# Low parts of all weights made once in the first two encoder steps, kept in DRAM, and loaded in every later stage

**Profiler page.** One profiled execution on the slowest core, in us unless ns is written; L12 is line 12 of the kernel. 1 busy time (PEld: TensorE's weight loads), 2 busy tenths in 40 slices (PEclk: granted clock), 3 DMA queues, 4 the chain that ended last, 5 costly groups with the idle time before them and its releaser, 6 DMA issues.

```text
span 3496.2 us, 39400 instructions
## 1 busy us (share of the span) xinstructions
PE 2922.7 (84%) x12376; PEld 2376.3 (68%) x12376; DVE 1652.1 (47%) x1726; ACT 934.1 (27%) x1487; POOL 2052.0 (59%) x1657
## 2 busy tenths in 40 slices
PE   9999999999989898999888997766676899646356
PEld 7878878788877676877777786655555677534235
DVE  0130111120216654122755225878796888685953
ACT  3242113242012242103142201221123333232332
POOL 6434226444176477766467854578776667685641
PEclk9999999999999999999999998888889999878678
DMA  5323334323354434346434345444436333221110
GB/s 165 97 86 97 109 137 135 100 82 97 107 157 135 123 94 127 120 141 185 117 97 126 118 138 187 129 134 130 122 118 199 122 125 108 85 80 52 43 48 18
DMA packets 323217, 401.06 MB, mean 115 GB/s; under 512 B 23921, under 2 KB 172401, under 8 KB 322546
## 3 DMA queue, kind: packets, MB, share of 16 engines
q1 hardware_dynamic: 283776, 324.08, 31.1%
q10 hardware_dynamic: 38258, 74.86, 5.9%
q0 software_dynamic: 1024, 0.07, 0.1%
HBM read 315.03 MB, written 83.89 MB: 114 GB/s over the span
## 4 chain that ended last, share of the span: by engine, by line
issue 36%; POOL 32%; PE 14%; DVE 9%; DMA 4%; ACT 2%; SPq 2%; POOLq 1%; ACTq 0%; DVEq 0%
POOL w_lo L489 16%; POOL pv L517 5%; PE ps L1031 5%; PE ps L1032 4%; PE ps L1033 4%; POOL pv L521 4%; POOL a_lo L489 2%; DMA vv<-qkv_scratch 1%; POOL ao L523 1%; POOL rl L603 1%; POOL strength L538 1%; POOL rows L593 1%; DVE prod L1275 1%; DVE ww L1522 1%; DVE cc L1500 1%
## 5 line engine op out<-in xcount | busy, mean ns | idle before, releaser
L489 POOL TENSOR_TENSOR w_lo<-raw,w_hi 128x512 fp32r<-128x512 f32 x792 | 1129.1, 1435 | 1103.2 <-ACT w_hi L701 1102.2
L701 ACT ACTIVATE w_hi<-raw 128x512 fp32r<-128x512 f32 x792 | 491.0, 629 | 1767.7 <-PE ps L1033 1410.0
L1031 PE MATMUL ps<-w_hi,a_hi 128*128 128x512 f32 x1568 | 638.6, 407 | 178.7 <-POOL w_lo L489 139.8
L1031 PE MATMUL ps<-a_hi,w_hi 128*128 128x512 f32 x1456 | 603.6, 415 | 178.3 <-POOL w_lo L489 88.2
L1032 PE MATMUL ps<-w_lo,a_hi 128*128 128x512 f32 x1568 | 632.0, 403 | 0.0
L1033 PE MATMUL ps<-w_hi,a_lo 128*128 128x512 f32 x1568 | 630.4, 402 | 0.0
L1032 PE MATMUL ps<-a_lo,w_hi 128*128 128x512 f32 x1456 | 590.1, 405 | 0.0
L1033 PE MATMUL ps<-a_hi,w_lo 128*128 128x512 f32 x1456 | 588.6, 404 | 0.0
L1031 PEld LDWEIGHTS ps<-w_hi,a_hi 128*128 128x128 f32 x1568 | 308.5, 197 | 259.5 <-POOL w_lo L489 154.9
L1031 PEld LDWEIGHTS ps<-a_hi,w_hi 128*128 128x128 f32 x1456 | 288.3, 198 | 256.8 <-POOL w_lo L489 104.4
L1033 PEld LDWEIGHTS ps<-w_hi,a_lo 128*128 128x128 f32 x1568 | 307.3, 196 | 66.2
(11 more groups left out here) (126 smaller groups left out, 3072.5 us busy)
## 6 DMA issues: line engine op xcount, KB each, us to landing
raw<-enc_w SPq DMA_DIRECT2D x560, 256.0 KB, 2.7
qkv_scratch<-stage ACTq DMA_DIRECT2D x192, 256.0 KB, 2.3
qk<-qkv_scratch SPq DMA_DIRECT2D x128, 256.0 KB, 4.9
raw<-xs SPq DMA_DIRECT2D x96, 256.0 KB, 2.8
vv<-qkv_scratch SPq DMA_DIRECT2D x64, 256.0 KB, 5.2
att_scratch<-ao SPq DMA_DIRECT2D x64, 256.0 KB, 3.3
raw<-wo SPq DMA_DIRECT2D x64, 256.0 KB, 4.8
at_in<-att_scratch ACTq DMA_DIRECT2D x16, 1024.0 KB, 8.5
```

Source lines behind the costliest of these rows:

```text
L489: pool.tensor_tensor(lo, raw[:, j, 0:width], hi.bitcast(F32), ALU.subtract)\
L701: act.activation(dst, raw[:, j, 0:width], ACT.Identity).then_inc(hi_done, 1)
L1031: pe.matmul(out, lh, rh, start=start, stop=False)
```

**Old kernel.**

- median of 3 runs: 3499.68 us
- the profiled execution, its span: 3499.21 us, 3496.2 us
- TensorE busy: 2922.7 us (84%), 12376 matmuls
- VectorE busy: 1652.1 us (47%)
- GpSimd busy: 2052.0 us (59%)
- ScalarE busy: 934.1 us (27%)
- moved by DMA: 401.06 MB
- `w_lo` subtractions on GpSimd (L489): x792, 1129.1 us

**Computes.**

```
def enc(W1, b1, g, be, W2, b2):
    h = gelu(ln(x @ W1.T + b1, g, be))
    return (h @ W2.T + b2).reshape(B, N, D)
sr, si = enc(er_...), enc(ei_...)
qr, kr, vr = heads(sr @ Wq_r.T + bq_r), ...      # the same with si for qi, ki, vi
ar = einsum('bhnd,bhmd->bhnm', qr, kr) + einsum(..., qi, ki)
ai = einsum('bhnd,bhmd->bhnm', qi, kr) - einsum(..., qr, ki)
w = softmax(sqrt(ar**2 + ai**2 + 1e-8) * HD**-0.5)
out_r, out_i = einsum('bhnm,bhmd->bhnd', w, vr), ...
attn_r, attn_i = out_r @ Wo_r.T + bo_r, out_i @ Wo_i.T + bo_i
R = attn_r @ int_Wr[n] - attn_i @ int_Wi[n]      # for each n of 4
I = attn_r @ int_Wi[n] + attn_i @ int_Wr[n]
phase = arctan2(Ii * Rj - Ri * Ij, Ri * Rj + Ii * Ij)
f = cos(phase) * strength                        # strength: rows gathered from 4 tables by ids
sup_r, sup_i = einsum('bijd,bjd->bd', f, R), einsum(..., I), both over their common norm
mr, mi = sup_r @ meas_Mr.T - sup_i @ meas_Mi.T, sup_r @ meas_Mi.T + sup_i @ meas_Mr.T
z = gelu(ln(sqrt(mr**2 + mi**2) @ post_W.T + post_b))
h = relu(concat([z, r_x]) @ W_top1 + b_top1)
y = relu(h @ W_top2 + b_top2) @ W_top3
```

**Change tried.** In steps 0 and 1 each encoder weight's low part, made by GpSimd as before, is also stored to DRAM (`enc_lo`, 140 chunks a step, 256 KB each). In the same two steps the 76 late chunks (wo, int_w, top1, post_w, top2) are loaded, rounded, subtracted and stored to `late_lo` through two small buffers of their own, 38 a step, one after each quad of ring chunks and ten near the step's end. From step 2 on no weight is subtracted: ScalarE issues a load of the stored low part into `w_lo` just before it rounds the high part, once TensorE has used the slot; SyncE's raw loads wait for `hi_done` in place of `lo_done`; TensorE waits for `hi_done` and `lo_loaded`. GpSimd still subtracts for the chunks of xs. Its other work stays in the same order. Nothing is changed on VectorE. The diff's core:

```diff
@@ -67,6 +67,12 @@
 RAW_MIX0 = STEPS * RAW_STEP
 USE_MIX0 = STEPS * USE_STEP
 TAIL0 = HALVES * RAW_MIX
+LOWS_E0 = 2 * RAW_STEP
+LOWS_E1 = LOWS_E0 + 2 * KX
+USE_ROUNDS = USE_STEP // RING
+EARLY = 2 * KD + 8 * N + (KD + KX) + 3 * KD + 4
+EARLY_STEP = EARLY // 2
+EARLY_QUADS = 28
...
+        pre_raw = place("pre_raw", [P, 2, 512], F32, q0)
+        pre_hi = place("pre_hi", [P, 2, 512], F32R, q0 + 4 * KB)
+        pre_lo = place("pre_lo", [P, 2, 512], F32R, q0 + 8 * KB)
...
         ri = nc.dram_tensor("ri_scratch", [HALVES, N, 2, BT, P, D], F32).ap()
+        enc_lo = nc.dram_tensor("enc_lo_scratch", [2, USE_STEP, P, 512], F32).ap()
...
@@ -233,6 +249,25 @@
         bank = lambda s, b: ps[:, 4 * s + b, :]
         block = ctx.enter_context(nc.Block())
+        WO_AT, INT_AT, TOP1_AT = 0, 2 * KD, 2 * KD + 8 * N
+        POST_AT, TOP2_AT = TOP1_AT + KD + KX, TOP1_AT + KD + KX + 3 * KD
+        def early_item(i):
+            if i < INT_AT:
+                return wo[i // KD, i % KD], 512
+            if i < TOP1_AT:
+                i -= INT_AT
+                return int_w[i // 8, i // 4 % 2, i % 4], 512
+            if i < POST_AT:
+                return top1[i - TOP1_AT], 512
+            if i < TOP2_AT:
+                i -= POST_AT
+                return post_w[i // KD, i % KD], 512
...
+            def reload(chunk, j, src, lows, cols_=512):
+                sp.wait_ge(hi_done, chunk - (RING - 1))
+                sp.wait_ge(lo_done, lows)
+                sp.dma_start(raw[:, j, 0:cols_], src).then_inc(raw_loaded[j], 16)
+            def store_lo(t, chunk, use, j):
+                sp.wait_ge(lo_done, chunk + (RING + 1))
+                sp.dma_start(enc_lo[t, use], w_lo[:, j, :].bitcast(F32)).then_inc(lo_stored[j], 16)
+            def early_store(i):
+                sp.wait_ge(pre_lo_done, i + 1)
+                width = early_item(i)[1]
+                sp.dma_start(late_lo[i, :, 0:width], pre_lo[:, i % 2, 0:width].bitcast(F32))\
+                    .then_inc(pre_stored[i % 2], 16)
+            def early_load(i):
+                if i >= 2:
+                    early_store(i - 2)
+                src, width = early_item(i)
+                sp.dma_start(pre_raw[:, i % 2, 0:width], src).then_inc(pre_loaded[i % 2], 16)
...
+            QUADS = (USE_STEP - KX) // RING
+            def last_lows(t):
+                for j in range(RING):
+                    store_lo(t, (t + 1) * RAW_STEP - RING + j, USE_STEP - RING + j, j)
+            def first_start(t):
+                c0 = t * RAW_STEP
+                for q in range(KX // 2):
+                    for j in range(RING):
+                        k, c = 2 * q + j // 2, c0 + RING * q + j
+                        load(c, j, xs[0, k] if j % 2 == 0 else enc_w[t, k])
+                        if q and j % 2:
+                            store_lo(t, c - RING, k - 2, (k - 2) % RING)
+                        elif t and q == 0 and j == RING - 1:
+                            last_lows(t - 1)
+            def first_quads(t, first, last):
+                c0 = t * RAW_STEP + 2 * KX
+                for q in range(first, last):
+                    for j in range(RING):
+                        load(c0 + q * RING + j, j, enc_w[t, q * RING + (KX + j)])
+                        store_lo(t, c0 + q * RING + (j - RING), q * RING + (KX + j - RING), j)
+            def first_quad(t):
+                c0 = t * RAW_STEP + 2 * KX
+                for j in range(RING):
+                    load(c0 + j, j, enc_w[t, KX + j])
+                    if j % 2:
+                        k = KX - 2 + j // 2
+                        store_lo(t, t * RAW_STEP + 2 * k + 1, k, k % RING)
+            def first_step(t):
+                first_start(t)
+                first_quad(t)
+                at = t * EARLY_STEP
+                early_load(at)
+                for q in range(1, EARLY_QUADS):
+                    first_quads(t, q, q + 1)
+                    early_load(at + q)
+                at += EARLY_QUADS
+                for q in range(EARLY_QUADS, QUADS):
+                    first_quads(t, q, q + 1)
+                    if q > EARLY_QUADS:
+                        for _ in range(EARLY_UNITS):
+                            early_load(at)
+                            at += 1
+                assert at == (t + 1) * EARLY_STEP
             def step_start(c0, half, enc, first=0, last=KX // 2):
-                with sp.Fori(first, last) as q:
+                for q in range(first, last):
                     for j in range(RING):
                         k = q * 2 + j // 2
                         src = xs[half, k] if j % 2 == 0 else enc_w[enc, k]
-                        load(c0 + q * RING + j, j, src)
+                        reload(c0 + q * RING + j, j, src, RING + LOWS_E0 + KX * enc + q * 2 + (j // 2 - 1))
             def step_quads(c0, enc, first, last):
-                with sp.Fori(first, last) as q:
+                for q in range(first, last):
                     for j in range(RING):
...
+            first_step(0)
+            first_step(1)
+            for e in range(2):
                 c0, i0, i1 = e * RAW_STEP + 2 * RAW_STEP, e * 2, e * 2 + 1
-                step_start(c0, 1, e, 0, 3)
+                if e == 0:
+                    for j in range(RING):
+                        load(c0 + j, j, xs[1, j // 2] if j % 2 == 0 else enc_w[0, j // 2])
+                    last_lows(1)
+                    for i in (EARLY - 2, EARLY - 1):
+                        early_store(i)
+                    for j in range(2):
+                        sp.wait_ge(pre_stored[j], 16 * EARLY_STEP)
+                step_start(c0, 1, e, 1 - e, 3)
...
                         src = wo[q, j] if q < 2 else int_w[n, q - 2, j]
-                        load(n * 16 + (RAW_MIX0 + half * RAW_MIX + 4 * q + j), j, src)
+                        reload(n * 16 + (RAW_MIX0 + half * RAW_MIX + 4 * q + j), j, src,
+                               LOWS_E1 + RING + half * KX)
...
             pool.affine_select(out=ident[:, :], in_=ident[:, :], compare_op=ALU.not_equal, fill=1.0,
                                base=0, pattern=[[-1, P]], channel_multiplier=1).then_inc(consts, 1)
-            def low(chunk, j, hi, lo, width=512):
+            def low(chunk, j, hi, lo, width=512, stored=None):
                 pool.wait_ge(hi_done, chunk + 1)
+                if stored is not None:
+                    pool.wait_ge(lo_stored[stored[0]], 16 * stored[1] + 16)
                 pool.tensor_tensor(lo, raw[:, j, 0:width], hi.bitcast(F32), ALU.subtract)\
                     .then_inc(lo_done, 1)
-            def lows(chunk):
-                for j in range(RING):
-                    low(chunk + j, j, w_hi[:, j, :], w_lo[:, j, :])
-            def step_start(c0):
+            def first_start(t):
+                c0 = t * RAW_STEP
                 for k in range(KX):
                     low(c0 + 2 * k, 2 * k % RING, a_hi[:, k, :], a_lo[:, k, :])
-                    low(c0 + (2 * k + 1), (2 * k + 1) % RING, w_hi[:, k % RING, :], w_lo[:, k % RING, :])
-            def step_quads(c0, first, last):
-                with pool.Fori(first, last) as q:
-                    lows(c0 + 2 * KX + q * RING)
+                    low(c0 + (2 * k + 1), (2 * k + 1) % RING, w_hi[:, k % RING, :], w_lo[:, k % RING, :],
+                        stored=(k % RING, t * USE_ROUNDS + k // RING))
+            def first_quads(t, first, last):
+                for q in range(first, last):
+                    for j in range(RING):
+                        low(t * RAW_STEP + 2 * KX + q * RING + j, j, w_hi[:, j, :], w_lo[:, j, :],
+                            stored=(j, q + (t * USE_ROUNDS + KX // RING)))
+            def early_low(i):
+                pool.wait_ge(pre_hi_done, i + 1)
+                if i >= 2:
+                    pool.wait_ge(pre_stored[i % 2], 16 * (i // 2))
+                width = early_item(i)[1]
+                pool.tensor_tensor(pre_lo[:, i % 2, 0:width], pre_raw[:, i % 2, 0:width],
+                                   pre_hi[:, i % 2, 0:width].bitcast(F32), ALU.subtract).then_inc(pre_lo_done, 1)
+            def x_lows(c0):
+                for k in range(KX):
+                    low(c0 + 2 * k, 2 * k % RING, a_hi[:, k, :], a_lo[:, k, :])
             def value(it, g, r, k=None):
@@ -527,9 +662,21 @@
                     value(it, g, r, k)
             QUADS = (USE_STEP - KX) // RING
-            with pool.Fori(0, 2) as t:
-                step_start(t * RAW_STEP)
-                step_quads(t * RAW_STEP, 0, QUADS)
+            for j in range(RING):
+                pool.sem_inc(lo_stored[j], 16)
+            for t in range(2):
+                first_start(t)
+                at = t * EARLY_STEP
+                for q in range(EARLY_QUADS):
+                    first_quads(t, q, q + 1)
+                    early_low(at + q)
+                at += EARLY_QUADS
+                for q in range(EARLY_QUADS, QUADS):
```

(136 more changed lines are left out.)

80 lines of the change are left out of this document (30 added, 50 removed).

**Effect.** The kernel now needs 3.6% less time.

The changed kernel takes 3374.82 us (median of 4 runs, 3374.01 to 3379.66); the kernel before takes 3500.17 us over the same runs. The ratio is 0.9639, with a 95% interval of 0.9621 to 0.9657: 125 us faster. The profiled execution's span is 3371.9 us.

What follows compares the result with a forecast made beforehand. The prediction took TensorE to be waiting for GpSimd's weight low parts where work is removed, with VectorE right behind later. Sum: 3500 - 50 - 90 + 10 + 15 = 3385 us; range 3300 to 3455 us, eight times in ten.

Steps and rivals of the forecast that it cites:

- 50 us forecast: Steps 2 and 3: of the 70.3 us that TensorE stands on `w_lo`, 50 us come back.
- 90 us less 15 us forecast: After 2150 us: 90 us of TensorE's 220.3 us of `w_lo` waits come back; low parts arriving by DMA cost 15 us.
- The step that said VectorE is right behind GpSimd: In 2400:2600 GpSimd is busy 157.81 and VectorE 156.03 of 200 us, so less than half of 220.3 us returns.
- The charge for bursts of loads: Where four slots come free at once, DMA loads of low parts are not hidden: 15 us added.
- 10 us forecast: Steps 0 and 1: 76 added subtractions, 109 us of GpSimd over 1030 us; 10 us for chunks waiting behind them.
- The way to slower: Steps 2 and 3: DMA share about 0.8, low parts arrive after 7.7 us of slack; 3560 us; slower given 0.10.

**Why the prediction was right.**

**The main cause.** The kernel gained 125 us (3500.2 to 3374.8) because GpSimd no longer makes the weights' low parts once its other work has begun. This paid in two ways. To part them, GpSimd was given a useless subtraction at every old place from step 2 to the last stream, with TensorE still fed by DMA; the kernel then took 3433.9 us. What stayed of the gain in that run is TensorE's freedom from GpSimd's order: 44.5 us in steps 2 and 3 (1112.2 to 1067.7), 7.6 us in the first half's streams and 14.6 us in the second's, 67 us in all. What went is GpSimd's time itself: 27.9, 28.1 and 13.8 us in the same stages, 70 us. The parting is rough: the useless subtractions gave back 495 of the 596 us of GpSimd's busy time that the change took away in these stages, so the share of GpSimd's time is rather larger than 70 us, and the first share also holds what the earlier loads into the ring gave (a raw load now waits for a rounding and no longer for a subtraction), which no run parts off.

Seen from TensorE, the gain is idle time and clock: of the 124.3 us by which the profiled span fell, 70.9 us are less idle time, and 53.4 us are the same 12376 matmuls taking less time (2922.7 to 2869.3 us busy) at a higher granted clock (0.915 to 0.926 over the span). The forecast counted waits only. Its direction, its place (the stages behind step 1) and its total, 3385 us, hold, the total in part by luck, as the stages show.

**Steps 2 and 3: 50 us forecast, 72.4 us measured.** The forecast gave back 50 of TensorE's 70.3 us of waiting for low parts, and that was right: TensorE's idle time there fell by 47.4 us (99.0 to 51.6). The other 25.0 us were put at nothing: the same matmuls took 988.2 us in place of 1013.2, at a granted clock of 0.98 in place of 0.95. Waits and clock go together in the trace: behind one wait of 24.6 us twelve matmuls took 5.00 us at the lower level, the next eleven 2.30 us at the higher one. One source of the waits was not named: GpSimd's late weighted values held up the next step, since SyncE's store of them stood ahead of the next step's loads. In the first 50 us of step 3 TensorE was busy 37.7 us before and 46.5 us after. How much of the 27.9 us goes this way and how much by VectorE's and ScalarE's waits was not measured.

**Behind step 3: 90 us less 15 us forecast, 81 us measured.** The step that said VectorE is right behind GpSimd, so that under half of the 220.3 us of waits comes back, was right: in the first half's streams 105.7 us of TensorE's waits for low parts went, and 42.7 us behind VectorE's evictions and 37.7 us behind ScalarE's rounding came. That the sum of 90 us fits is luck in part. TensorE's idle time behind step 3 fell by only 43 us; its busy time fell by 38 us (924.6 to 886.3), 26 of them in the first half's streams (334.1 to 308.3, granted clock 0.83 to 0.85). The forecast also missed that VectorE itself becomes faster, 278.8 to 229.7 us busy in the second half's streams. With GpSimd kept about as busy there by memsets as by useless subtractions (225 and 213 us), VectorE was busy 250.9 us in place of 271.0 and the stage took 303.2 us in place of 310.1. The charge for bursts of loads, 15 us, shows at one place, with half its size: the first half's dense product, where weights, input and low parts arrive by DMA at a share of 0.86, went from 83.5 to 90.9 us. Around it TensorE waited 24.4 us on loaded low parts and 28.0 us on GpSimd's low parts of the input, where it had waited 37.7 us on GpSimd in all. With the late weights split at each use it took 83.3 us. No run parts the low parts' loads from the later raw loads there.

**Steps 0 and 1: 10 us forecast, 29.4 us measured.** This term was mis-sized, and for a reason that the diff showed: not the amount of work, but its order. GpSimd took five early chunks before a quad of encoder weights, and ScalarE rounded the last two of the five only behind that quad, so the quad's low parts began 11 us after its first high part was ready, at four places in the two steps. With the last two put behind the quad on GpSimd the steps took 1016.4 us (1014.8 before), and the kernel 3350.6 us. The two mis-sized terms, 22 us too little gain in steps 2 and 3 and 19 us too little cost here, cancelled, and that is luck.

**The way to slower did not come.** The DMA share in steps 2 and 3 is 0.68, not 0.8; a low part lands in 3.0 us, and TensorE waited 11.1 us in all for them. Four chunks take 10.9 us between two evictions, so one takes 2.7 us and three slots ahead give about 8.2 us of slack, an estimate from these rows; the prediction put it at 7.7. By the same 2.7 us GpSimd's subtraction of 1435 ns is about half of a chunk's twelve matmuls, and not near them, as the prediction has it; its sum does not use that.

**What to carry to other kernels.**

Work that an engine repeats at every use can be stored and loaded again when the load hides in the ring's slack: 256 KB landed in 3.0 us against some 8 us of slack, and 280 stores cost about 1 us. When a chore is put into an engine's in-order program, put it behind what the critical engine waits for next, and check on the engine that feeds it that the two orders agree: four wrong places cost 28 us here, 76 chunks of work in the right places almost nothing. Count what leaving GpSimd does to its neighbours: to VectorE, and to loads that stand in SyncE's queue behind a store of GpSimd's results. And when waits of TensorE go, look at its busy time too: here 53 of the 124 us came as matmuls at a higher granted clock.

**What the runs showed of the hardware.**

VectorE's speed depended on what GpSimd did. An addition of 128x512 with both inputs in SBUF took 1761 to 1780 ns beside a GpSimd subtraction, 682 to 687 ns with GpSimd idle and 683 to 686 ns beside GpSimd memsets; VectorE's busy time in the second half's streams fell by 49 us without any change to its program. The Trainium skill (SBUF — State Buffer, Who interferes with whom) says that a VectorE instruction with two SBUF inputs contends with a GpSimd instruction that reads SBUF, "not with one that only writes it". The 1761 ns and more beside subtractions and the 685 ns beside memsets agree with it. The same section says that `tensor_scalar` can use both port pairs and then contends with GpSimd; the 408 ns that became 694 ns on average with memsets agree.

TensorE's matmuls took twice the time at the lower level of its clock: 0.42 us apiece at a granted clock of 0.50, right behind a wait of 24.6 us, and 0.21 us at 1.00.

DMA took the added traffic with little delay: at 209 GB/s and a share of 0.68 in steps 2 and 3 (130 GB/s and 0.43 before) TensorE's waits on loaded low parts summed to 11.1 us, and a raw chunk's median landing rose by 0.8 us over the whole kernel.
